# One tile in sixteen of the second graph layer gets its source rows from TensorE, with selection matrices that VectorE makes in place

**Trace summary.** How to read it: one execution, slowest core, us unless ns; L and a number is a source line. 1 busy time by engine, 2 the same in 40 slices (tenths; PEclk the granted TensorE clock), 3 DMA queues, 4 the chain that set the end, 5 groups by cost and what they waited for, 6 DMA issues and landing times.

```text
span 11844.5 us, 171732 instructions
## 1 busy us (share of the span) xinstructions
PE 7751.8 (65%) x51030; PEld 6310.3 (53%) x51030; DVE 5638.3 (48%) x18634; ACT 4126.7 (35%) x10816; POOL 7659.6 (65%) x7948
## 2 busy tenths in 40 slices
PE   0298741165555555999677777757777776777776
PEld 0188631144444444788566556545656554656655
DVE  8555500055555545223455555555555555555555
ACT  0199500034444442010233333333333333333332
POOL 2877777747777771000477777757777766777775
PEclk8555675576667666999888888878788887888888
DMA  9144441145555540788555555545555554555554
GB/s 296 43 102 103 105 126 44 44 109 149 148 146 147 149 102 16 244 250 249 151 159 158 159 157 158 159 113 159 159 157 159 157 147 124 158 160 159 157 160 131
DMA packets 1489318, 1709.03 MB, mean 144 GB/s; under 512 B 684282, under 2 KB 1199398, under 8 KB 1488288
## 3 DMA queue, kind: packets, MB, share of 16 engines
q1 hardware_dynamic: 1150800, 1294.43, 36.0%
q0 software_dynamic: 253984, 321.17, 12.6%
q10 hardware_dynamic: 83664, 82.78, 2.1%
HBM read 1433.00 MB, written 266.21 MB: 143 GB/s over the span
## 4 chain that ended last, share of the span: by engine, by line
POOL 52%; issue 19%; PE 18%; DVE 7%; DMA 2%; DVEq 1%; ACT 0%; POOLq 0%; SPq 0%; PEldq 0%; ACTq 0%
POOL sb_HG L704 38%; POOL edge_counts L758 13%; PE sums L1104 5%; PE sums L1228 4%; PE psC L1377 2%; DVE sb_ACC L2308 2%; DMA sb_HG<-attention_table,sb_NOW 1%; PE psA L1228 1%; PE psB L1228 1%; PE psD L1228 1%; PE psC L1228 1%; DVE sb_HG L1537 1%; DVE sb_HG L1538 1%; DMA edge_counts<-sb_HG 0%; PE psD L1356 0%
## 5 line engine op out<-in xcount | busy, mean ns | idle before, releaser
L704 POOL DMA_INDIRECT sb_HG<-attention_table,sb_NOW x4674 | 4454.2, 953 | 2817.2 <-issue 1405.1
L1377 PE MATMUL psC<-sb_BOUNDS 128*128 128x300 bf16 x14994 | 2155.5, 302 | 68.3 <-DMA sb_BOUNDS<-picks 66.2
L758 POOL DMA_INDIRECT edge_counts<-sb_HG x1625 | 1632.9, 1005 | 698.4 <-issue 490.1
L830 ACT ACTIVATE sb_H<-sb_iota_row,sb_H 128x128 f32<-128x128 f32 x6656 | 2029.6, 388 | 103.6 <-PE sums L1104 33.4
L704 POOL DMA_INDIRECT sb_HG<-feature_table,sb_NOW x1612 | 1544.0, 958 | 596.1 <-issue 491.0
L1377 PEld LDWEIGHTS psC<-sb_BOUNDS 128*128 128x128 bf16 x14994 | 1463.5, 101 | 628.6 <-DMA sb_BOUNDS<-picks 114.1
L2308 DVE TENSOR_TENSOR sb_ACC<-sb_ACC,sums 128x100 f32 x4992 | 1274.8, 255 | 1045.3 <-PE sums L1104 496.9
L1104 PE MATMUL sums<-sb_HG 128*128 128x100 f32 x9984 | 1678.7, 344 | 63.0 <-PE psC L1377 46.4
L1104 PEld LDWEIGHTS sums<-sb_HG 128*128 128x128 f32 x9984 | 1642.7, 259 | 108.1 <-issue 106.9
L1114 PEld LDWEIGHTS sums<-sb_HG 128*128 128x128 f32 x6656 | 1305.3, 296 | 354.0 <-issue 353.6
L1114 PE MATMUL sums<-sb_HG 128*128 x6656 | 1330.4, 382 | 173.5 <-issue 85.4
(11 more groups left out here) (539 smaller groups left out, 9858.7 us busy)
## 6 DMA issues: line engine op xcount, KB each, us to landing
sb_BOUNDS<-picks SPq DMA_DIRECT2D x2142, 224.0 KB
sb_HG<-edge_counts SPq DMA_DIRECT2D x1152, 256.0 KB, 3.4
picks<-sb_BOUNDS SPq DMA_DIRECT2D x357, 448.0 KB, 3.0
sb_H<-rel_rows SPq DMA_DIRECT2D x312, 512.0 KB
sb_HG<-in_edge_attr_dram SPq DMA_DIRECT2D x201, 384.0 KB
edge_counts<-sb_LW ACTq DMA_DIRECT2D x12, 6272.0 KB, 42.3
sb_HG<-attention_table,sb_NOW POOLq DMA_INDIRECT x4674
edge_counts<-sb_HG POOLq DMA_INDIRECT x1625
```

Source lines behind the costliest of these rows:

```text
L704: pool.indirect_dma_start(to, None, rows, bass.IndirectOffsetOnAxis(ap=index, axis=0)).then_inc(landed, 16)
L758: pool.indirect_dma_start(every_count, bass.IndirectOffsetOnAxis(ap=slot_of[:, f:f + 1], axis=0), tally[:, f:f + 1], None).then_inc(scatte ...
L830: last = nc.scalar.activation(apart[place][:, c, :], iota_row[:, :], ACT.Abs, bias=REL_neg[place][:, ds(k + c, 1)])
L1377: last = nc.tensor.matmul(psC[:, 0:PARTS * WT], pick_ring[:, piece % PICK_RING, k, :], table_parts[:, s, :, :].rearrange("p t d -> p (t d) ...
```

**Old kernel.**

| what | value |
|---|---|
| median of 3 runs | 11819.04 us (11816.0 to 11850.14) |
| the profiled execution | 11846.31 us, span 11844.5 us |
| busy, share of the span | PE 65%, PEld 53%, DVE 48%, ACT 35%, POOL 65% |
| chain that ended last, whole span | POOL 52% (L704 38%, L758 13%), issue 19%, PE 18%, DVE 7% |
| chain between 300 and 4600 us | L704 35.8%, L758 35.0%, issue 23.2% |
| gathers of the second layer, L704 | x1612, 1544.0 us busy, 958 ns each |
| scatters of counts, L758 | x1625, 1632.9 us busy, 1005 ns each |
| DMA over the span | 1709.03 MB, mean 144 GB/s |
| stores of picks | x357, 448.0 KB each |

**Reference program.**

```python
# x: 6250 x 96; src, dst: 206,250 edges sorted by dst (edge_index = stack(src, dst))
h = relu(layernorm(x)); x = x + gnn0(h)      # first layer
h = relu(layernorm(x)); x = x + gnn1(h)      # second layer
h = relu(layernorm(x)); x = x + gcn(h)       # three hops over the same edges
h = relu(layernorm(x)); x = x + gat(h)       # three layers of attention over the same edges

def gnn0(h):                                 # edge_attr_96: 206,250 x 96
    aggr = segment_sum(h[src] + edge_attr_96, dst, 6250)
    return (1 + eps) * h + relu(aggr @ W1 + b1) @ W2 + b2

def gnn1(h):                                 # edge_attr_32: 206,250 x 32
    aggr = segment_sum(relu(h[src] + edge_attr_32 @ We + be), dst, 6250)
    return relu(batchnorm(relu((h + aggr) @ W1 + b1) @ W2 + b2))
```

**Change tried.** In 98 groups of the second layer, every other one from the sixth on, GpSimd gathers seven tiles instead of eight. For the eighth, VectorE reads the 128 source indices, repeated on all partitions, makes 49 selection matrices of 128 x 128 bf16 in a ring of six pieces of seven, and TensorE multiplies them by a table of the nodes in three bf16 parts that VectorE makes at the start of the layer; VectorE adds the three parts of the sum and puts the rows in the ring. The work is spread over two groups, four pieces and three. BOUNDS now holds that table and ring, so the picks of attention are made and stored in the first layer, from its group 0 on, two pieces a group as before. The loads of the first layer beyond the first four groups now wait until the zeroing of the count matrix is done.

```diff
+    SKIP_FROM, SKIP_RING, SKIP_SPLIT = 5, 6, 4
...
+        row_table = BOUNDS[:, 0:NB * PARTS * D].rearrange("p (s t d) -> p s t d", s=NB, t=PARTS)
+        at = NB * PARTS * D
+        skip_masks = BOUNDS[:, at:at + SKIP_RING * PIECE * P].rearrange("p (r s e) -> p r s e", r=SKIP_RING, s=PIECE)
+        at += SKIP_RING * PIECE * P
+        skip_block = BOUNDS[:, at:at + P]
...
+        SKIPS = list(range(SKIP_FROM, LOADS - 1, 2))
+
+        def gathered_tiles(g):
+
+            return LAST_LOAD if g == LOADS - 1 else U - 1 if g in SKIPS else U
+
+        def gathered_in_slot(g):
+
+            return 16 * sum(gathered_tiles(n) for n in range(g % SIX, g + 1, SIX))
...
+                def skipped_sources(m):
+
+                    if m >= 2:
+                        sp.wait_ge(skip_matched, m - 1)
+                    first = P * (U * SKIPS[m] + U - 1)
+                    sp.dma_start(skip_src[m % 2], src[first:first + P].partition_broadcast(P)).then_inc(skip_src_in[m % 2], 16)
+
+                load(0, 0)
+                load(1, 1)
+                skipped_sources(0)
+                skipped_sources(1)
+                for g in range(2, LOADS - 1):
+                    emptied(g)
+                    load(g, g % 2)
+                    if g % 2 == 1 and 2 <= (g + 1) // 2 < len(SKIPS):
+                        skipped_sources((g + 1) // 2)
+                emptied(LOADS - 1)
+                load_ends(to[1], attr, SEM["attr_in1"])
...
+                for g in range(RING0 - LAG):
+                    load(g, g % RING0)
+                sp.wait_ge(filled, NG)
                 sp.wait_ge(bounds_saved, 16)
                 next_unit = 0
-                for g in range(2, LOADS):
-                    while next_unit < UNITS and PIECES_OF_ROW * next_unit // PIECE_STEP <= g + 3:
+                for g in range(RING0 - LAG, LOADS):
+                    step = g - (RING0 - LAG)
+                    while next_unit < UNITS and PIECES_OF_ROW * next_unit // PIECE_STEP <= step + 4:
                         pick_rows(next_unit)
                         next_unit += 1
-                    emptied(g)
                     if g < LOADS - 1:
-                        load(g, g % 2)
+                        load(g, g % RING0)
                     else:
-                        load_ends(to[1], attr, SEM["attr_in1"])
-                    if g >= 3:
-                        store_pieces(g - 3)
-                assert next_unit == UNITS and PIECE_STEP * (LOADS - 3) >= GEN_PIECES
-
-            def load_tiles(t, attr):
-
-                def emptied(g):
-
-                    sp.wait_ge(SEM["seg_done"], g + (t.base["seg_done"] + LAG + 1 - RING0))
-
-                def load(g, slot):
-                    emptied(g)
-                    sp.dma_start(ring0[:, U * slot:U * (slot + 1), 0:D], tiles_of(attr, U * g, U)).then_inc(attr_in[slot], 16)
-
-                whole = (LOADS - 1) // RING0
-                for g in range(LOADS - 1):
-                    load(g, g % RING0)
-                emptied(LOADS - 1)
-                slot = (LOADS - 1) % RING0
-                load_ends(ring0[:, U * slot:U * (slot + 1), 0:D], attr, attr_in[slot])
+                        emptied(LOADS - 1)
+                        slot = (LOADS - 1) % RING0
+                        load_ends(ring0[:, U * slot:U * (slot + 1), 0:D], attr, attr_in[slot])
+                    store_pieces(step)
+                assert next_unit == UNITS and PIECE_STEP * (LOADS - RING0 + LAG) >= GEN_PIECES
...
-                    rows(g, g // SIX, g % RING1, U if g < LOADS - 1 else LAST_LOAD)
+                    rows(g, g // SIX, g % RING1, gathered_tiles(g))
...
+            def sum_skipped(m, pieces):
+
+                if m < 0 or m >= len(SKIPS):
+                    return
+                for c in pieces:
+                    n = PIECES_OF_ROW * m + c
+                    if c == 0:
+                        pe.wait_ge(row_table_made, 1)
+                        pe.wait_ge(skip_placed, m)
+                    pe.wait_ge(skip_made, n + 1)
+                    for k in range(PIECE):
+                        s = PIECE * c + k
+                        last = nc.tensor.matmul(psD[:, 0:PARTS * D], skip_masks[:, n % SKIP_RING, k, :],
+                                                row_table[:, s, :, :].rearrange("p t d -> p (t d)"),
+                                                start=(s == 0), stop=(s == NB - 1))
+                    last.then_inc(skip_used, 1)
+                if pieces[-1] == PIECES_OF_ROW - 1:
+                    pe.wait_ge(skip_used, PIECES_OF_ROW * (m + 1))
+                    pe.sem_inc(skip_summed, 1)
+
             attr_product(0, t.base["attr_in0"] + 16, 1, 0)
             for g in range(GROUPS):
                 turn(g, g % 2, (g + 1) // 2 + (2 if g + 1 == LOADS - 1 else 1), g + 1 < LOADS, g < LOADS)
+                if g % 2 == 0:
+                    sum_skipped(g // 2 - 1, range(0, SKIP_SPLIT))
+                else:
+                    sum_skipped((g - 3) // 2, range(SKIP_SPLIT, PIECES_OF_ROW))
...
+            def make_picks(c):
+
+                u, slot = c // PIECES_OF_ROW, c % GEN_RING
+                if c == 0:
+                    dve.wait_ge(bounds_saved, 16)
+                if c % PIECES_OF_ROW == 0:
+                    if c:
+                        dve.wait_ge(picks_made, c)
+                    dve.wait_ge(picks_in[u % 2], 32 * (u // 2 + 1))
+                    v.scalar_tensor_tensor(block_here, lanes_in[u % 2], iota_col[:, 0:1], blocks_in_rows[u % 2],
+                                           ALU.is_equal, ALU.mult).then_inc(block_matched, 1)
+                    dve.wait_ge(block_matched, u + 1)
+                if c >= GEN_RING:
+                    dve.wait_ge(picks_stored[slot], AFTER_ZEROED + 16 * (c // GEN_RING))
+                for k in range(PIECE):
+                    last = v.tensor_scalar(made_picks[:, slot, :, k, :], block_here.rearrange("p (t e) -> p t e", t=PICKED),
+                                           float(PIECE * (c % PIECES_OF_ROW) + k + 1), None, ALU.is_equal)
+                last.then_inc(picks_made, 1)
+
             for g in range(GROUPS):
                 add_up(t0, g, g % 2, D + 1)
+                for c in range(PIECE_STEP * g, min(PIECE_STEP * (g + 1), GEN_PIECES)):
+                    make_picks(c)
...
+            for n in range(GEN_RING):
+                dve.wait_ge(picks_stored[n], stored_in_slot(n))
+            rows = H[:, 0:NB, :]
+            link(v.tensor_tensor(rows, rows, row(R_BE).broadcast_to([P, NB, D]), ALU.add))
+            for n in range(PARTS - 1):
+                link(v.tensor_copy(row_table[:, :, n, :], rows))
+                link(v.tensor_tensor(rows, rows, row_table[:, :, n, :], ALU.subtract))
+            v.tensor_copy(row_table[:, :, PARTS - 1, :], rows).then_inc(row_table_made, 1)
+            dve.wait_ge(row_table_made, 1)
             v.tensor_scalar(REL_neg[1], REL[:, 0:TILES], -1.0, None, ALU.mult).then_inc(rel_ready, 1)
 
+            def match_skipped(m):
+
+                dve.wait_ge(skip_src_in[m % 2], 16 * (m // 2 + 1))
+                if m:
+                    dve.wait_ge(skip_made, PIECES_OF_ROW * m)
+                link(v.tensor_scalar(lane_i, skip_src[m % 2], P - 1, None, ALU.bitwise_and))
+                link(v.tensor_scalar(block_i, skip_src[m % 2], lane_bits, None, right))
+                link(v.tensor_copy(lane_f, lane_i))
+                link(v.tensor_scalar(block_f, block_i, 1.0, None, ALU.add))
+                v.scalar_tensor_tensor(skip_block, lane_f, iota_col[:, 0:1], block_f, ALU.is_equal, ALU.mult)\
+                 .then_inc(skip_matched, 1)
+                dve.wait_ge(skip_matched, m + 1)
+
+            def mask_skipped(m, pieces):
+
+                if m < 0 or m >= len(SKIPS):
+                    return
+                if 0 in pieces:
+                    match_skipped(m)
+                for c in pieces:
+                    n = PIECES_OF_ROW * m + c
+                    if n >= SKIP_RING:
+                        dve.wait_ge(skip_used, n - SKIP_RING + 1)
+                    for k in range(PIECE):
+                        last = v.tensor_scalar(skip_masks[:, n % SKIP_RING, k, :], skip_block,
+                                               float(PIECE * c + k + 1), None, ALU.is_equal)
+                    last.then_inc(skip_made, 1)
+
             def add_product(g, nth, slot, at):
 
-                dve.wait_ge(t1.gathered[slot], 16 * U * nth + (16 * (U if not isinstance(g, int) or g < LOADS - 1 else LAST_LOAD)))
+                dve.wait_ge(t1.gathered[slot], gathered_in_slot(g))
+                if g in SKIPS:
+                    m = SKIPS.index(g)
+                    dve.wait_ge(skip_summed, m + 1)
+                    v.tensor_reduce(ring1[:, U * at + U - 1, :], whole(psD), AX.X, ALU.add).then_inc(skip_placed, 1)
+                    dve.wait_ge(skip_placed, m + 1)
                 for q in range(2):
```

(54 more changed lines are left out.)

**Estimate beforehand.** The prediction took GpSimd's scatters and gathers to bound the kernel; -124 us for gathers, +25 for TensorE and +35 for slower GpSimd gave -64, so about 11,760 us, range 11,690 to 11,890 us.

**Effect.** The edit cost 6.4% of the run time.

The changed kernel takes 12,579.86 us (median; 12,575.4 to 12,586.82) against 11,824.22 us: the ratio is 1.0638, with a 95% interval of 1.0626 to 1.0651. It is 6.4% slower, and outside the predicted range of 11,690 to 11,890 us. The ratios of the experiments are to runs of the kernel before that were made beside them, with medians of 11,829.91 us (the first three experiments) and 11,836.25 us (the last two).

A forecast was written before the change was run, and what follows sets the result against it.

The forecast's parts named there:

- That GpSimd bounds the layer before: Second layer: GpSimd's row gathers, one after another from about 2480 to 4500 us, set the end.
- That 98 gathers less are worth 124 us on the path: Second layer: 98 of 1,612 gathers removed at 1.26 us each, 124 us, all on GpSimd's path.
- It just fits: Second layer, two groups: TensorE's 18.6 us, 7.1 of it added matmuls, against GpSimd's 18.9 us for 15 gathers.
- 25 us for groups in which TensorE ends last: Second layer: 25 us added for groups where TensorE, also waiting for ScalarE and VectorE, ends last.
- That the clock rises as in attention: Second layer: TensorE's granted clock should rise from 0.69, as attention with the same density has 0.82.
- The other side: Second layer: clock stays low, TensorE needs 21 us per two groups and bounds, scatters slow; 11,900 us; slower had chance 0.20.
- VectorE's new matrices as about the same work as the old: Second layer, per group: VectorE swaps 14 operations of 159 ns for 24.5 of half the width, about the same work.
- That VectorE's picks can move to the first layer at no price: First layer: 2,499 moved operations, about 400 us, end that stage some 250 us later; TensorE's waiting absorbs the delay.
- 35 us for GpSimd beside a busier VectorE and the stores: About 1,100 scatters and gathers each slow by 0.03 us beside busier VectorE and 160 MB of stores, some 35 us.

The follow-up runs named there:

- the first three experiments: Changed kernel with ScalarE's copy behind the relu, 11,732.2 us; with one of seven added matmuls, 11,876.44 us; with no ungathered tiles, 11,841.58 us.
- the last two: Changed kernel with 20 more matmuls per group in TensorE's idle stretch, 12,046.52 us; kernel before with ScalarE's copy behind the relu, 11,865.04 us.

**Why the prediction was wrong.**

**The main cause.** The added matmuls lengthen a loop that runs through the order of two programs, and that loop is longer than GpSimd's work. TensorE's program has, per group, the flips and the product of the next group's edge attributes, the sum, and then 24.5 added matmuls. ScalarE's has the copy of the flipped attributes, the next one-hot matrix, the relu. The copy waits for the flips, the flips stand behind the added matmuls, one-hot matrix and relu wait behind the copy, and the next sum waits for the relu. In the trace after, this takes 13.4 us a group (13.2 on average over the layer) while 7.5 gathers would take 9.5 us. With the copy put behind the relu in ScalarE's program, nothing else touched, the kernel (below, the reordered kernel) took 11,732.2 us instead of 12,579.86 us, and was 0.85% faster than the kernel before. The same edit to the kernel before made it 0.24% slower, so it removes what the change brought, and is no gain of its own.

**What made it so large.** The loop leaves TensorE idle for 3.4 us ahead of each sum, and in the sum behind that stretch the matmuls run slower: 16 of them take 3.72 us, against 1.92 us in the reordered kernel, where TensorE has no such stretch there. The mean granted clock of the second layer is 0.75 against 0.95, between the levels of 1.2 and 2.4 GHz. With 20 useless matmuls per group put into the idle stretch, order as in the changed kernel, the granted clock was 1.00, the sum took 2.02 us, and the kernel 12,046.52 us: 533 of the 756 us of loss came back for more work. The other 222 us are in the main what the loop costs at the full clock: 10.7 us a group against 9.9 before, by the span of the layer's sums, and the last sum of the layer 211 us later than before, of which the moved picks alone make 8 us. The order itself is worth more than that: at a granted clock of 0.95 the reordered kernel is 314 us faster than this one at 1.00. The Trainium skill, "TensorE: Matmul & The Clock Gate", section "HAM oscillation — how this bites in real kernels", tells of this pattern: bursts of matmuls with a wait between them, each starting throttled again. This case's trace agrees, with 3.72 us for a sum behind a wait of 3.48 us and 2.02 us for the same sum behind one of 0.99 us; here the wait is for ScalarE and not for a DMA.

**Where the time lies.** In the profiled executions the first sum of the second layer starts at 2531.9 instead of 2488.7 us, the last at 5279.5 instead of 4540.6 us. The 43 us at its start are hardly lost: with the picks moved but all tiles gathered the first sum came 41 us later too, and the last only 8 us later (4548.4 us). The loss arises in the layer, whose span from first to last sum grew by (5279.5 - 2531.9) - (4540.6 - 2488.7) = 696 us and whose end came 739 us later.

**Point by point.**

- That GpSimd bounds the layer before: right. The chain between 2560 and 4480 us lies on its gathers and their issue gaps for 99.8%.
- That 98 gathers less are worth 124 us on the path: right once GpSimd sets the pace. In the reordered kernel the gathers span 1,912 us instead of 2,034 us, 122 less. In the changed kernel nothing of it reaches the end.
- "It just fits", 18.6 us of TensorE's work in the 18.9 us of 15 gathers: this step failed. The amount came out right, in part by luck: TensorE is busy for 0.70 of the 26.8 us of two groups, 18.9 us, of which the 49 added matmuls at 171 ns make 8.4 us instead of the forecast 7.1, and the rest 10.5 instead of 11.5. But adding up busy times says how long an engine needs at least, and not how long the loop is of which its work is a part. Two rounds of the loop took 26.8 us at the changed kernel's clock, in place of the 18.9 us that the gathers allow: TensorE and ScalarE waited for each other in turn.
- 25 us for groups in which TensorE ends last: the same step, and the term that it made far too small. With the picks moved and all tiles gathered the kernel took 11,841.58 us. The changed kernel takes 738 us more, though 124 us of gathers are gone, so the term was some 860 us. In the reordered kernel, 109 us faster than that one, it is some 15 us.
- That the clock rises as in attention: it rose, from 0.69 to 0.75, but not to attention's 0.82. The premise of a like density did not match the forecast's own sum: attention keeps TensorE busy for 71% (1639.47 of 2300 us), 18.6 of 18.9 us would be 98%. In the event the share was 70%, with the idle stretch in each group, and it was filling that stretch that took the clock to 1.00. The added matmuls took 171 ns each (822.7 us / 4,802) against 146 in attention (2193.1 / 14,994).
- The other side was named as 21 us for two groups at a low clock, 11,900 us, by the amount of TensorE's work. It was not the amount: TensorE's work was 18.9 us, and all of it fitted when the order was changed.
- VectorE's new matrices as about the same work as the old: too low, at no cost. 24.5 operations of 116 ns (291.9 us / 2,520) make 2.8 us a group, 14 of 159 ns made 2.2 us; VectorE is busy for 50%.
- That VectorE's picks can move to the first layer at no price: nearly right. The sums of that layer end at 1632 instead of 1368 us, 264 later (250 forecast), and its last scatter starts 17 us later. With the move alone the kernel took 11,841.58 us, ratio 1.0013 (1.0004 to 1.0023), 12 us more.
- 35 us for GpSimd beside a busier VectorE and the stores: too much. The scatters ended 17 us later, the gathers lost nothing: 637 in 800 us in the reordered kernel, with VectorE busy for 71% of it, and 634 before, with 53%.

In the reordered kernel the terms are -124 us for the gathers, 12 us for the move and some 15 us for TensorE, -97 us in all, against the forecast -124, 35 and 25; measured beside runs of the kernel before (11,829.91 us) it is 98 us faster. So the forecast of 11,760 us came within 30 us of the kernel in which the added matmuls stand off the loop, and not of the one that it was made for.

**What to carry to other kernels.**

Before work is put into the program of an engine with idle time, follow one round of the loop there: what stands behind the new work in its program, which engine waits for that, and what stands behind that wait in the other engine's program, down to the same point one round later. The sum of that round must stay below the pace of the engine that bounds; busy shares cannot tell. Move the step that waits for the new work to the end of the other engine's round, as here for 848 us, or put the new work where the engine waits anyway; the latter was tried here only with matmuls of no use, 20 of which fitted into the gap. A new order can make a loop of its own: in the kernel before it had one of 10.24 us a group against 10.1 us of gathers. And where TensorE idles once per round, compare the durations of the matmuls behind the gap with the same ones elsewhere: here 3.72 us behind a wait of 3.48 us, 2.02 us behind one of 0.99 us. The Trainium skill, "Perfetto Trace Analysis", section "Optimization Strategy", advises to look up which semaphore each gap of the engine waits on; here the gap of 3.4 us before each sum, ended by the relu, led to the cause.

**What the runs showed of the hardware.**

- More TensorE work made the kernel faster: 20 extra matmuls in each group took the mean granted clock from 0.75 to 1.00 and the group from 13.2 to 10.7 us, by the span of the layer's 208 groups.
- Fewer matmuls lowered the clock: with one in seven of the added matmuls left, in the same order, the granted clock was 0.65 instead of 0.75. The kernel took 11,876.44 us (a single run), 144 us more than the reordered one, which has 4,116 matmuls more and a granted clock of 0.95.
- With 357 stores of 448 KB beside the scatters the DMA share of the same 1000 us in the first layer was 0.82 instead of 0.42 (242 instead of 107 GB/s), and the scatters came at the same pace: 762 indirect DMAs against 761.
